# The fourth group's word-wide compare of units 1 to 7 on VectorE instead of ScalarE, in an eight-core graph-attention kernel

**Profiler page.** How to read it: one execution, slowest core, us unless ns; L and a number is a source line. 1 busy time by engine, 2 the same in 40 slices (tenths; PEclk the granted TensorE clock), 3 DMA queues, 4 the chain that set the end, 5 groups by cost and what they waited for, 6 DMA issues and landing times.

```text
span 234.3 us, 9437 instructions; the slowest of 8 cores (228.1 to 234.3 us)
## 1 busy us (share of the span) xinstructions
PE 180.6 (77%) x4300; PEld 169.9 (72%) x4300; DVE 196.7 (84%) x385; ACT 182.8 (78%) x199; POOL 141.9 (61%) x104
## 2 busy tenths in 40 slices
PE   7499929977457999994898992999699796999000
PEld 6248818777457999993897982999699796999000
DVE  2039997999775996999999999969998999987882
ACT  2409996599997499959999994999999999466220
POOL 1060005898999999999339996896394095673000
PEclk9679995699589999999599998599889999799755
DMA  5949999999996000000293010000000000002222
GB/s 120 314 46 74 76 85 87 91 85 123 116 114 130 6 3 6 3 4 3 71 324 151 36 62 0 3 3 6 3 3 3 3 6 6 3 3 86 96 96 95
DMA packets 7540, 14.89 MB, mean 64 GB/s; under 512 B 579, under 2 KB 5062, under 8 KB 7494
## 3 DMA queue, kind: packets, MB, share of 16 engines
q0 software_dynamic: 1152, 4.19, 21.7%
q1 hardware_dynamic: 6192, 9.77, 14.2%
q10 hardware_dynamic: 150, 0.27, 0.3%
HBM read 24.65 MB, written 2.16 MB: 114 GB/s over the span
## 4 chain that ended last, share of the span: by engine, by line
DVE 52%; PE 32%; issue 6%; ACT 4%; DMA 3%; SPq 0%; DVEq 0%
DVE GL L653 10%; DVE GL L650 10%; PE acc L552 6%; PE acc L548 6%; PE acc L549 6%; PE acc L550 6%; DMA GL<-x_cols 3%; ACT Us L405 3%; DVE seen L662 3%; DVE st L685 3%; PE acc L498 3%; PE acc L509 2%; DVE acc L673 2%; DVE acc L675 2%; DVE hx L677 2%
## 5 line engine op out<-in xcount | busy, mean ns | idle before, releaser
L548 PE MATMUL acc<-Xh,GL 128*128 128x65 f16 x1024 | 144.4, 198 | 14.7 <-DVE GL L653 14.7
L552 PE MATMUL acc<-Xh,GL 128*128 128x65 f16 x1024 | 144.2, 199 | 6.6 <-issue 6.6
L550 PE MATMUL acc<-Xh,GL 128*128 128x65 f16 x1024 | 144.2, 199 | 4.2 <-issue 4.2
L549 PE MATMUL acc<-Xh,GL 128*128 128x65 f16 x1024 | 144.3, 200 | 1.2 <-issue 1.2
L548 PEld LDWEIGHTS acc<-Xh,GL 128*128 128x128 fp8e4 x1024 | 104.2, 102 | 17.3 <-DVE GL L653 13.5
L405 ACT ACTIVATE Us<-sB,sd 128x1024 fp8e4<-128x1024 f32 x84 | 111.8, 1442 | 0.0
L552 PEld LDWEIGHTS acc<-Xh,GL 128*128 128x128 fp8e4 x1024 | 103.8, 101 | 6.3 <-issue 6.3
L550 PEld LDWEIGHTS acc<-Xh,GL 128*128 128x128 fp8e4 x1024 | 104.4, 102 | 3.3 <-issue 3.3
L549 PEld LDWEIGHTS acc<-Xh,GL 128*128 128x128 fp8e4 x1024 | 103.4, 101 | 1.6 <-issue 1.6
L653 DVE SCALAR_TENSOR_TENSOR GL<-Us,Mt 128x2048 uint32<-128x2048 uint32 (+1 forms) x19 | 46.9, 2470 | 0.0
L650 DVE TENSOR_TENSOR GL<-Us,Mt 128x2048 uint32<-128x2048 uint32 (+1 forms) x19 | 43.3, 2282 | 4.2 <-ACT Us L405 4.1
(11 more groups left out here) (135 smaller groups left out, 213.2 us busy)
## 6 DMA issues: line engine op xcount, KB each, us to landing
Mt<-adj_cols POOLq DMA_DIRECT2D x8, 512.0 KB, 25.7
sB<-score_rows SPq DMA_DIRECT2D x6, 512.0 KB, 12.5
GL<-x_cols SPq DMA_DIRECT2D x4, 512.0 KB, 8.9
hb<-x SPq DMA_DIRECT2D x2, 1024.0 KB, 9.8
out<-hb SPq DMA_DIRECT2D x1, 1024.0 KB, 4.5
out<-hb SPq DMA_DIRECT2D x1, 512.0 KB, 3.1
out<-hb SPq DMA_DIRECT2D x2, 256.0 KB, 2.7
wc<-w_cols ACTq DMA_DIRECT2D x1, 256.0 KB, 3.2
```

Source lines behind the costliest of these rows:

```text
L548: nc.tensor.matmul(to[:, 0:E1], upper[:, :, c], v[:, 0:E1], start=first, stop=False, skip_group_check=True)
L549: nc.tensor.matmul(to[:, 0:E1], upper[:, :, c], v[:, E1:2 * E1], start=False, stop=False, skip_group_check=True)
L550: nc.tensor.matmul(to[:, E1:2 * E1], lower[:, :, c], v[:, 2 * E1:3 * E1], start=False, stop=False, skip_group_check=True)
L552: last = nc.tensor.matmul(to[:, E1:2 * E1], lower[:, :, c], v[:, 3 * E1:4 * E1], start=False, stop=(q == Q - 1 and c == 3), skip_group_che ...
```

**Timings so far.**

- median of 3 runs: 236.21 us (235.78 to 236.69)
- the profiled execution: 236.12 us, span 234.3 us on the slowest core
- PE busy: 180.6 us (77%)
- DVE busy: 196.7 us (84%)
- ACT busy: 182.8 us (78%)
- POOL busy: 141.9 us (61%)
- granted TensorE clock, mean of each core: 0.866 to 0.907
- ACT, wide compare, line 400: 28 of 1134 ns, 30.4 us
- ACT, byte compare, line 405: 84 of 1442 ns, 111.8 us

**Reference program.**

```python
def gnn(x, adj):                                   # B, N, D = 8, 2048, 256; H, HO = 4, 64; adj holds 0 or 1
    h = einsum('bnd,hde->bhne', x, W)
    e_src, e_dst = einsum('bhne,hte->bhtn', h, a_src), einsum('bhne,hte->bhtn', h, a_dst)
    weight = leaky_relu(mask * (e_src[..., :, None] + e_dst[..., None, :]), 0.01)
    weight = where(adj[:, None] == 0, -1e9, weight)
    dst = einsum('bhij,bhje->bhie', softmax(weight), h) + bias
    out = relu(dst) + h
    return layernorm_64(out) * gamma + beta        # per head
out = layernorm(x + gnn(x, adj))
```

**Change tried.** From unit 1 on, ScalarE makes three wide passes a unit instead of four. The wide pass of the fourth group is made by VectorE: it adds the bias of the group's fourth neighbour and writes 1.0 or 0.0 as a 32-bit float, whose top byte is the fourth neighbour's byte. ScalarE then writes the other three bytes (0 to 2). VectorE makes this pass for unit n+2 right behind the second masks of unit n+1, and for unit 1 behind the last masks of unit 0.

```diff
@@ compare_pair(n, q), ScalarE
-                for m in range(2):
+                for m in range(1 if q else 2):
                     words = Us[:, q + m].rearrange("p i c -> p (i c)").bitcast(I32)
                     nc.scalar.activation(words, sB[:, n % SCORE_SLOTS, :], ACT.Relu, bias=sd[:, h, 1, 4 * (q + m):4 * (q + m) + 1],
                                          scale=1.0, saturate=True).then_inc(wide_set, 1)
                 for m in range(2):
-                    act.wait_ge(wide_set, k - 3 + m)
-                    for c in range(1, 4):
+                    on_vector = q + m == Q - 1
+                    if on_vector:
+                        act.wait_ge(words_set, n)
+                    else:
+                        act.wait_ge(wide_set, 3 * (n - 1) + q + m + 1)
+                    for c in range(0 if on_vector else 1, 3 if on_vector else 4):
                         last = nc.scalar.activation(Us[:, q + m, :, c], sB[:, n % SCORE_SLOTS, :], ACT.Relu,
@@ VectorE
+            def compare_words(n):
+
+                if n < 2:
+                    dve.wait_ge(sB_set, 2 * n + 2)
+                else:
+                    dve.wait_ge(sB_in[n], 16)
+                dve.wait_ge(gl_done, 4 * n)
+                words = Us[:, Q - 1].rearrange("p i c -> p (i c)").bitcast(F32)
+                V.tensor_scalar(words, sB[:, n % SCORE_SLOTS, :], sd[:, n % H, 1, TILES - 1:TILES], 0.0, ALU.add, ALU.is_gt
+                                ).then_inc(words_set, 1)
+
@@
             masks(0, 2, 1)
             masks(0, 3, 1)
+            compare_words(1)
             mean_parts()
             masks(1, 0, 2)
             dve.wait_ge(exp_done, 3)
@@
             for n in range(LAST - 1):
                 if n < 2:
                     masks(n + 1, 2, 2)
+                    compare_words(n + 2)
                     unit(n)
                 else:
                     unit(n)
                     masks(n + 1, 2, 2)
+                    compare_words(n + 2)
                 if n >= 1:
                     unit_factors(n - 1)
```

More of the change, by code:

```diff
@@ L213, in fast_pass @@
         wide_set = sem("wide_set")
+        words_set = sem("words_set")
         gl_done = sem("gl_done")
```

**Predicted.** The prediction took VectorE, 52% of the chain, to bound the kernel. Its terms, 2.4 + 0.5 + 1.2 - 1.1 = 3.0 us, were lowered to 2.1 us for a possibly shorter pass: 238.3 us, range 235.9 to 240.3.

**Outcome.** The kernel now needs 1.5% more time.

The changed kernel took 239.59 us (median of 4 runs, 238.83 to 240.37). The kernel before, timed beside it and with the runs above, took 236.0 us. The ratio is 1.015, 95% interval 1.010 to 1.020, so about 3.5 us slower.

A forecast was written before the change was run, and what follows sets the result against it.

The forecast's parts named there:

- Which engine bounds: Between about 50 and 212 us three engines run almost full; the chain runs 52% through VectorE, 4% through ScalarE.
- ScalarE's saving, 1.1 us, once: At 89.93 us VectorE waits for ScalarE's bytes, so unit 2's masks can start about 1.1 us earlier.
- Units 1 and 2, free: VectorE has slack before these units, so their two added passes cost nothing.
- Units 3, 4 and 5, 2.4 us: Passes of units 3 and 4, without idling, cost 2.4 us; unit 5's is hidden in VectorE's 1.90 us wait for TensorE.
- Units 6 and 7, 0.5 and 1.2 us: Unit 6's pass is hidden in 0.71 us but for 0.5; unit 7's delays TensorE's masks past 187.47 us by 1.2.
- the discount: The sum of 3.0 us was lowered to 2.1 us because a pass with a single tensor input may be shorter.
- The sum from rows: At 1.2 us a pass, waits included: 2.4 + 0.5 + 1.2 - 1.1 = 3.0 us slower.
- The way to no loss: VectorE's pass takes about half of 1.18 us, mostly while waiting for TensorE; 1.1 us saved stay, giving about 235.3 us.
- The sum of about 1 us by that length alone: At two float32 elements a cycle a pass would be an estimated 0.7 us and the total loss about 1 us.

The follow-up runs named there:

- the later place: The change with VectorE's passes of units 2 to 7 one step later, behind the first masks of unit n+2: 242.97 us against 237.22, ratio 1.018.

**Why the prediction was right in direction and short in size.**

The main cause: VectorE was already the engine on the chain, and from unit 3 on it got five more passes there, which with their starts take about 5.3 us (4.67 us of passes and 0.12 us at each, from 0.87 us of chain for a pass of 0.75 us), while ScalarE's seven saved wide passes of 1.08 us gave back about one. Some 1.3 us of the passes went into time in which VectorE had waited for TensorE (0.81 us before the output of unit 4 and 0.48 before unit 5's, in the mean over the cores). That accounts for 5.3 - 1.3 - 1.1 = 2.9 of the 3.4 us; the other 0.5 us are within the uncertainty of the traces. With VectorE's seven passes alone added to the kernel before, ScalarE keeping its four wide passes, the time from unit 0's output to the end grew by 4.26 us; with ScalarE's seven wide passes alone left out, and nothing in their place, it fell by 0.81 us; with both, the change, it grew by 3.40 us. With the passes of units 1 and 2 alone moved it fell by 0.56 us; the ratio of times there was 0.999 (0.995 to 1.003), against 1.016 (1.009 to 1.023) with all of VectorE's passes added and none of ScalarE's taken away. The two intervals do not meet. The two falls, by themselves, are smaller than the uncertainty of the traces, about 1 us.

- **Which engine bounds.** The forecast read from the chain that ended last (VectorE 52%, ScalarE 4%) that work moved from ScalarE to VectorE is paid and hardly repaid. That held: ScalarE had 6 us less to do, and its waits for VectorE's masks before its wide passes grew from 4.3 to 10.2 us in the mean over the 8 cores.
- **ScalarE's saving, 1.1 us, once.** It was to count only before the second masks of unit 2, where VectorE idles for ScalarE's bytes. With ScalarE's wide passes alone left out the stretch from unit 0 to unit 2 was 1.13 us shorter, which is more than its uncertainty of an estimated 0.6 us, and no later one was by more than 0.11 us. The times of that kernel (ratio 1.002, 0.997 to 1.007) are too wide to show 0.8 us.
- **Units 1 and 2, free.** The pass of unit 2 stands before VectorE's wait for TensorE, 3.78 us on the slowest core. With the passes of units 2 to 7 moved behind the next masks, ScalarE waited some 20 us in all for its words, and the kernel was 1.8% slower than before. So it is their place, ahead of time in which VectorE waits anyway, that made these two free.
- **Units 3, 4 and 5, 2.4 us.** Unit 0 to unit 4 grew by 1.46 us; the forecast had 2.4 - 1.1 = 1.3. VectorE's idle time before the output of unit 4, 1.02 us in the mean over cores before, is 0.21 us after: that took up most of unit 5's pass. The forecast had hidden the pass whole in 1.90 us, which was the wait of one core; three of the eight had 0.1 us there.
- **Units 6 and 7, 0.5 and 1.2 us.** Their sum was nearly right and its two terms were mis-sized: from unit 4 to unit 6 the time grew by 1.83 us, not 1.7, but split as 0.99 and 0.85. Unit 7's cost 0.85 us, where an undisturbed pass takes 0.87. Unit 6's should have cost 0.87 us less the 0.48 us of idle time (mean over cores) that it took up, but the stretch of unit 4's output, in which it lies, also has small operations that took longer: the seven behind its statistics take 2.66 us after and 1.99 before, in the mean over the cores. Core 1 after, with GpSimd busy until 163.41 us:

```profile
158.02 5.39 POOL L323 TENSOR_TENSOR hb<-hb,betaB 128x512 f32<-128x512 f32 x4
```

```profile
161.03 1.06 DVE L703 TENSOR_TENSOR lnT<-st 128x8 f32<-128x8 f32 x1
...
162.29 1.15 DVE L706 TENSOR_SCALAR lnM<-lnT 128x8 f32<-128x8 f32 x1
```

and core 1 before, the same two operations, with GpSimd busy until 161.71 us:

```profile
157.67 4.04 POOL L322 TENSOR_TENSOR hb<-hb,betaB 128x512 f32<-128x512 f32 x3
```

```profile
161.33 0.41 DVE L687 TENSOR_TENSOR lnT<-st 128x8 f32<-128x8 f32 x1
...
161.94 0.17 DVE L690 TENSOR_SCALAR lnM<-lnT 128x8 f32<-128x8 f32 x1
```

  Such long ones were there before too, on core 2 at the same two operations (0.86 and 1.17 us); what changed is on how many cores they fell beside GpSimd's work. In units 2 and 3 the same operations took 0.4 us less each after the change, so this is no cost of the loop as a whole, and that it explains the extra 0.5 us of unit 6 was not tested.
- **The step that failed: the discount.** The sum from rows was 3.0 us; it was cut to 2.1 us because a pass with one input might be shorter than the 1.2 us taken. The passes were shorter where GpSimd left them alone (0.75 us), but 1.10 and 1.32 us in the mean in units 3 and 4, and 0.12 us more each in the chain. A pass that began while GpSimd was running an operation ended 0.55 to 0.58 us behind the end of that operation. The loss was 3.4 us by the traces and about 3.5 by the times. With a reduction of 0.69 us in place of each pass it was 2.29 us: that is near the discounted figure, which stands for a pass that never waits. Which share of the missing 1.3 us is the stretching stays open, as the 1.1 us between the two kernels are within their uncertainty.
- **The way to no loss** (a pass of half the length, in time in which VectorE waits for TensorE) needed idle time in each round. The length was nearly so, 0.75 us where half of 1.18 is 0.59, but only beside an idle GpSimd; the idle time of VectorE was not there in units 3 and 4.

The Trainium skill, "VectorE: DVE Perf Modes", section "The perf-mode tier table", has float32 tensor_scalar within SBUF at two elements a cycle and tensor_reduce at one. The trace agrees: 0.75 us for 1024 elements where undisturbed, beside 0.69 us for a reduction over 512. The sum of about 1 us by that length alone was too small, and not only because the passes ran beside GpSimd: reductions of 0.69 us, none of them stretched, cost 2.29 us. Each takes 0.80 us of the chain with its start, and the idle time of 1.90 and 0.71 us, read on one core, is 1.02 and 0.48 us in the mean over the cores. "SBUF — State Buffer", section "Who interferes with whom", also of the Trainium skill, says that a tensor_scalar at that double rate takes a port pair that VectorE shares with GpSimd, that whichever of the two issues first keeps the pair for its whole instruction while the other is blocked, and that a tensor_reduce never contends. The runs agree: passes of 0.75 to 1.60 us, the long ones ending 0.55 to 0.58 us behind the GpSimd operation that they had found running, and reductions of 0.69 us at the same places.

**What to carry to other kernels.**

Before work is moved from one full engine to another, look in the chain for which of them the loop waits for: here both were over three quarters busy, but on the slowest core 52% of the chain ran through one and 4% through the other. Idle time that is to hide an operation is read on every core, not on the slowest alone. Price each copy by its place, free where the engine idles behind it and full elsewhere, and do not take a discount that holds only for an operation that runs undisturbed. An operation moved within one engine's order into an apparently free place has a consumer as well: check when that one wants it.

**What the runs showed of the hardware.**

- A float32 compare of 128x1024 on VectorE took 0.74 to 0.76 us where no GpSimd operation was running at its start. One that began while a GpSimd operation was running ended 0.55 to 0.58 us behind the end of that operation: mostly 0.93 to 0.96, 1.34 to 1.45 or 1.6 us in the change, and up to 1.77 us at the later place, where the end was 0.55 to 0.56 us behind. A reduction over 512 columns took 0.69 us in all 56 places.
- This compare started 0.11 us behind the end of the masks (128x2048) whose result it waited for. At the later place, behind masks that it did not have to wait for, it started 0.08 us before their end.
- VectorE's small operations on 128x8 took 0.15 to 0.18 us mostly, and up to 1.27 us beside a GpSimd operation, before the change and after. Those of over 0.3 us ended 0.01 to 0.04 us behind the end of a GpSimd operation.
